# The next batch's attention, projection and second norm inside this batch's feed-forward

**Profile.** How to read it: one execution, slowest core, us unless ns; L and a number is a source line. 1 busy time by engine, 2 the same in 40 slices (tenths; PEclk the granted TensorE clock), 3 DMA queues, 4 the chain that set the end, 5 groups by cost and what they waited for, 6 DMA issues and landing times.

```text
span 2056.5 us, 24653 instructions
## 1 busy us (share of the span) xinstructions
PE 1724.4 (84%) x8088; PEld 734.5 (36%) x8088; DVE 766.5 (37%) x1416; ACT 677.6 (33%) x880; POOL 239.2 (12%) x194
## 2 busy tenths in 40 slices
PE   1543767879999877879999877889999888799998
PEld 1322322234444421234444321234444321244443
DVE  4999743342351234332351234331441243301101
ACT  2995343322223223322223233331223232322222
POOL 1000000121111100211111100111111101111111
PEclk8555857889999987889999986889999976899999
DMA  7784100012233220012232220022233220023332
GB/s 238 261 270 150 39 1 1 1 52 87 62 93 95 77 102 1 1 62 77 77 93 92 77 89 1 1 75 78 63 95 105 64 75 1 0 87 93 106 107 87
DMA packets 82406, 161.18 MB, mean 78 GB/s; under 512 B 13729, under 2 KB 32673, under 8 KB 82305
## 3 DMA queue, kind: packets, MB, share of 16 engines
q1 hardware_dynamic: 82304, 159.84, 24.3%
HBM read 130.45 MB, written 29.36 MB: 78 GB/s over the span
## 4 chain that ended last, share of the span: by engine, by line
PE 63%; issue 23%; DVE 8%; ACT 3%; POOL 2%; DVEq 1%; POOLq 1%; ACTq 0%; PEldq 0%
PE ringB L909 25%; PE ringO L919 6%; PE ringT L919 6%; PE ringO L836 4%; DVE pmx L1207 4%; PE ringO L839 4%; PE ringA L788 3%; PE ringA L758 2%; PE ringA L772 2%; PE ringB L821 2%; PE ringT L821 1%; ACT qkT L606 1%; PE ringA L731 1%; POOL ihl L460 1%; PE ringO L847 1%
## 5 line engine op out<-in xcount | busy, mean ns | idle before, releaser
L909 PE MATMUL ringB<-xT,wgu 128*128 128x512 f16 x3072 | 692.2, 382 | 3.5 <-ACT xT L644 3.5
L909 PEld LDWEIGHTS ringB<-xT,wgu 128*128 128x128 f16 x3072 | 302.3, 99 | 371.8 <-issue 14.7
L1297 DVE SCALAR_TENSOR_TENSOR it<-ringB,mu,gl 128x512 f32<-128x512 f32 x128 | 96.1, 751 | 797.0 <-PE ringB L909 796.2
L460 POOL TENSOR_TENSOR ihl<-it,ihl 128x512 f16<-128x512 f32 x128 | 159.6, 1247 | 1010.6 <-ACT ihl L663 1010.6
L1207 DVE TENSOR_REDUCE pmx<-ringA 128x32 f32<-128x512 f32 x256 | 167.0, 687 | 212.7 <-PE ringA L788 206.5
L659 ACT ACTIVATE gl<-ringB,dg 128x512 f32<-128x512 f32 x128 | 88.0, 687 | 406.5 <-PE ringB L909 406.3
L663 ACT ACTIVATE ihl<-it 128x512 f16<-128x512 f32 x128 | 80.6, 630 | 332.3 <-DVE it L1297 332.3
L919 PE MATMUL ringO<-wdn,ihl 128*128 128x512 f16 x768 | 186.7, 379 | 0.4 <-POOL ihl L460 0.4
L919 PE MATMUL ringT<-wdn,ihl 128*128 128x512 f16 x768 | 186.6, 379 | 0.0
L788 PE MATMUL ringA<-qkT 96*128 96x512 f16 x256 | 117.5, 484 | 78.4 <-DVE pmx L1207 78.3
L615 ACT ACTIVATE pe_exp<-ringB,exp_scale 128x1024 f32<-128x1024 f32 x64 | 71.2, 1113 | 165.3 <-PE ringB L821 165.2
(11 more groups left out here) (188 smaller groups left out, 1593.4 us busy)
## 6 DMA issues: line engine op xcount, KB each, us to landing
wgu<-wscratch SPq DMA_DIRECT2D x128, 512.0 KB, 3.9
wdn<-wscratch SPq DMA_DIRECT2D x128, 256.0 KB, 2.7
wscratch<-xnT SPq DMA_DIRECT2D x32, 512.0 KB, 3.0
wscratch<-xnT SPq DMA_DIRECT2D x32, 256.0 KB, 2.2
pe_exp<-L_ffn_gate_W_packed_dram SPq DMA_DIRECT2D x32, 128.0 KB, 2.7
pe_exp<-n_L_ffn_up_W_packed_dram SPq DMA_DIRECT2D x32, 128.0 KB, 2.8
xn<-in_x_dram SPq DMA_DIRECT2D x4, 1024.0 KB, 5.1
x_sb<-in_x_dram SPq DMA_DIRECT2D x4, 1024.0 KB, 5.4
```

The costliest lines, as they stand in the source:

```text
L460: pool.tensor_tensor(ihl[:, n, 1, :], it[:, n, :], ihl[:, n, 0, :], ALU.subtract).then_inc(s_il, 1)
L909: i = pe.matmul(ringB[:, m, :], w[:, wl, m, k, :], xT[:, xl, k, :], start=(k == 0 and e == 0), stop=(k == KT - 1 and e == 2))
L1297: dve.scalar_tensor_tensor(it[:, n, :], ringB[:, 1, :], mu[:, bass.ds(c, 1)], gl[:, n, :], ALU.mult, ALU.mult).then_inc(s_it, 1)
```

**Starting point.**

| what | value |
|---|---|
| time, median of three runs (lowest, highest) | 2052.24 us (2049.24, 2052.58) |
| time of the profiled execution | 2058.27 us |
| its span, first to last instruction | 2056.5 us |
| TensorE busy | 1724.4 us, 84% of the span |
| VectorE busy | 766.5 us, 37% |
| ScalarE busy | 677.6 us, 33% |
| GpSimd busy | 239.2 us, 12% |
| mean granted TensorE clock | 0.875 |

**Task.**

```python
x = x + tanh(g_xattn[0]) * xattn(layernorm(x), ctx_1024, ...)
x = x + tanh(g_ffn[0]) * ffn(layernorm(x), ...)

# xattn: q = ln(x @ Wq + bq); k, v from y[:, :-16]; k_dca, v_dca from y[:, -16:]
#        (softmax(q k) v + softmax(q k_dca) v_dca) @ Wo + bo
# ffn:   gate = x @ Wg.T; up = x @ Wu.T; out = (gelu_tanh(gate) * up) @ Wd.T
```

**Modification.** All work of batch b+1 up to its transposed, normalised input `xT` is cut into pieces and placed in the feed-forward of batch b. A chunk has six slots (`MIC`): two for gate, two for up, two for down, each followed by a piece of the next batch. The preparation takes three steps per chunk in chunks 0 to 11, the 16 attention steps (four heads by 128 keys each) take chunks 12 to 27, projection and second norm take chunks 28 to 30. The transposes into `xT` stand between the last down products of the batch. So that PSUM has room, the down product is no longer held in four banks over all chunks: after each group of four chunks, one tile of 128 tokens per chunk is computed over the four chunks in one bank (`down_bank`), and VectorE adds it into the sum `facc` in SBUF. The exponentials have two buffers in place of three, the score pairs share one pair of banks (two pairs for batch 0, which still goes alone), the maxima of the later groups one bank, and the Gelu's output one buffer. The second norm's transposes are in fp32, and the split into high and low part comes behind them. Several buffers now share memory (`vf` with `xn`, the attention's small ones with `cat`).

The diff, cut to its core:

```diff
+MIC = 6
+GC = 4
+NG = NC // GC
+IR = 2 * GC
...
+CH_TQ = CH_TK + H // 2 + 1
+SLOTS_N = CH_TQ + H // 2
...
+A0 = SLOTS_N // 3
+E0 = A0 - 2
+Z0 = A0 + STEPS
...
+AHEAD = ((0, 1, 3, 4), (0, 1, 2, 3, 4, 5), (0, 1, 2, 3, 4, 5), ())
...
+        facc = sb("facc", [P, TT, D], F32)
...
-        pe_exp = sb("pe_exp", [P, SLOTS, QD, S], F32)
+        pe_exp = sb("pe_exp", [P, R, QD, S], F32)
...
-        wdn = sb("wdn", [P, R, 2 * D], F16)
+        wdn = sb("wdn", [P, GC, 2 * D], F16)
...
+        vf = xn
...
+        def max_bank(b, m):
+            if m < QD * TT:
+                return (max_ring, ringO[:, 1, :])[m % R]
+            return ringA[:, m % R, :] if alone(b) else max_ring
+
+        def max_ahead(b, m):
+            return R if alone(b) or m < QD * TT else 1
+
+        def score_pair(b, p):
+            return (ringT, ringB)[p % R] if alone(b) else ringT
+
+        def score_ahead(b):
+            return R if alone(b) else 1
+
+        def wide(tt):
+            return (ringT[:, 0, :], ringT[:, 1, :], max_ring, ringO[:, 1, :])[tt]
...
+        def early(c, m):
+            if c == E0:
+                return range(2 * m, 2 * m + 2)
+            if c == E0 + 1 and m < 2:
+                return range(2 * MIC + 2 * m, 2 * MIC + 2 * m + 2)
+            return ()
+
+        def later(c, m):
+            s = c - A0
+            if not 0 <= s < STEPS - TT or m not in AHEAD[s % TT]:
+                return ()
+            return ((s // TT + 1) * QD * TT + sum(len(a) for a in AHEAD[:s % TT]) + AHEAD[s % TT].index(m),)
+
+        def quad_end(c):
+            return c >= A0 + TT and (c - A0) % TT == 0
...
+            def exps(b, s, i):
+                if i == 0 and s >= R:
+                    act.wait_ge(s_pv, b * PV_N + pv_done(s - R))
+                act.wait_ge(sb_full, b * SB_N + (2 * s + i + 1))
+                act.activation(pe_exp[:, s % R, 2 * i:2 * i + 2, :].rearrange("p j t -> p (j t)"),
+                               score_pair(b, 2 * s + i)[:, :, :].rearrange("p j t -> p (j t)"), ACT.Exp,
+                               scale=exp_scale[:, 0:1]).then_inc(sb_free, 1)
...
+            def side(b, c, m):
+                s = c - A0
+                if s < 0 and m % 2:
+                    prepare(b, 3 * c + m // 2)
+                if c == A0 - 1 and m >= 4:
+                    maxima(b, 0, m - 4)
+                if quad_end(c) and m in (1, 5):
+                    context(b, s // TT - 1, m // 5)
+                if 0 <= s < STEPS and m in (0, 2):
+                    exps(b, s, m // 2)
+                if 0 <= s < STEPS - TT and s % TT == TT - 1 and m in (4, 5):
+                    maxima(b, s // TT + 1, m - 4)
+
+            def turned2(b):
+                for tt in range(TT):
+                    act.wait_ge(t2_full, b * TT + (tt + 1))
+                    act.activation(xT[:, 0, :, tt * P:(tt + 1) * P], wide(tt).rearrange("p (k t) -> p k t", k=KT),
+                                   ACT.Copy).then_inc(s_xh, 1)
+
...
+            def gelu(b, c):
+                act.wait_ge(g_full, b * NC + (c + 1))
+                act.wait_ge(s_it, b * NC + (c + 1))
+                act.activation(gl[:, :], ringB[:, 0, :], ACT.Gelu_apprx_tanh, scale=dg[:, c:c + 1]).then_inc(g_free, 1)
+
+            def high2(b, c):
+                act.wait_ge(s_it, b * NC + (c + 2))
+                act.wait_ge(d_full, b * NC + (TT * (c // GC - 1) + IR))
+                act.activation(ihl[:, c % IR, 0, :], it[:, c % R, :], ACT.Copy).then_inc(s_ih, 1)
...
+                    if c > 0:
+                        high2(b, c - 1)
+                    for m in range(MIC):
+                        if m == 1:
+                            gelu(b, c)
+                        if not last:
+                            side(b + 1, c, m)
+                high2(b, NC - 1)
+                if not last:
+                    turned2(b + 1)
...
+            def scores(b, s, i):
+                q, k = s // TT, s % TT
+                pe.wait_ge(tm_free, b * TM_N + (2 * q + i + 1))
+                pe.wait_ge(sb_free, b * SB_N + (2 * s + i + 1 + R - score_ahead(b)))
+                for j in range(2):
+                    h = q * QD + 2 * i + j
+                    e = pe.matmul(score_pair(b, 2 * s + i)[:, j, :], kT[0:KW, h, k * P:(k + 1) * P], qT[0:KW, h, :],
+                                  start=True, stop=True)
+                e.then_inc(sb_full, 1)
...
+            def weigh(b, s):
+                q, k = s // TT, s % TT
+                pe.wait_ge(sb_free, b * SB_N + (2 * s + 2 + R))
+                if k == 0 and q > 0:
+                    pe.wait_ge(s_cx, b * CX_N + 2 * q)
...
+                for j in range(QD):
+                    h = q * QD + j
+                    pe.matmul(column(0, j), vf[:, k, h * HD:(h + 1) * HD], pe_exp[:, s % R, j, :],
+                              start=(k == 0), stop=(k == TT - 1))
+                for j in range(QD):
+                    e = pe.matmul(column(1, j), den_sum[:, k // (TT - 1), :], pe_exp[:, s % R, j, :],
+                                  start=(k == 0), stop=(k == TT - 1))
+                e.then_inc(s_pv, 1)
...
+            def side(b, c, m):
+                s = c - A0
+                if s < 0 and m % 2:
+                    prepare(b, 3 * c + m // 2)
+                for t in early(c, m):
+                    pe.wait_ge(pt_free, b * PT_N + (PT_Q + t // (2 * TT) + 1 + R))
+                    max_scores(b, t)
+                if c == A0 - 1 and m >= 4:
+                    turn_max(b, 0, m - 4)
+                if c == A0 and m == 0:
+                    pe.wait_ge(pt_free, b * PT_N + (PT_N + R))
+                if 0 <= s < STEPS and m in (0, 2):
+                    scores(b, s, m // 2)
+                if 0 < s <= STEPS and m == 1:
+                    weigh(b, s - 1)
+                if quad_end(c) and m == 4:
+                    weigh_dca(b, s // TT - 1)
+                for t in later(c, m):
+                    pe.wait_ge(tm_free, b * TM_N + 2 * (s // TT + 1))
+                    max_scores(b, t)
+                if 0 <= s < STEPS - TT and s % TT == TT - 1 and m in (3, 5):
+                    turn_max(b, s // TT + 1, m // 5)
+                if c == Z0 and m in (0, 2, 5):
+                    project(b, m // 2, range(NQ - 1))
+                if c == Z0 + 1 and m == 0:
+                    project(b, 3, range(NQ - 1))
+                if c == Z0 + 1 and m in (3, 5):
+                    for tt in (m - 3, m - 2):
+                        project(b, tt, (NQ - 1,))
+
+            def turn2(b):
+                for tt in range(TT):
+                    pe.wait_ge(s_l2n, b * TT + (tt + 1))
+                    v = xn[:, tt, :].rearrange("p (j c r) -> p j r c", j=2, r=2)
+                    for k in range(KT):
+                        i = pe.transpose(wide(tt)[:, k * P:(k + 1) * P], v[:, k // 2, k % 2, :], ident[:, :])
+                    i.then_inc(t2_full, 1)
...
+            def gate_up(b, c, m, part):
+                w = wgu[:, c % R, :].rearrange("p (l m k c) -> p l m k c", l=2, m=2, k=KT)
+                if part == 0:
+                    if m == 0:
+                        pe.wait_ge(s_loadg[c % R], b * (16 * NC // R) + (c // R) * 16 + 16)
+                        if c == 0:
+                            pe.wait_ge(s_xl2, b * TT + TT)
+                        pe.wait_ge(g_free, b * NC + (c + 1))
+                    else:
+                        pe.wait_ge(s_it, b * NC + (c + 1))
+                for k in range(2 * part, 2 * part + 2):
+                    for e, (wl, xl) in enumerate(((0, 0), (0, 1), (1, 0))):
+                        i = pe.matmul(ringB[:, m, :], w[:, wl, m, k, :], xT[:, xl, k, :],
+                                      start=(k == 0 and e == 0), stop=(k == KT - 1 and e == 2))
+                if part:
+                    i.then_inc(u_full if m else g_full, 1)
+
+            def down(b, g, tt, part):
+                if part == 0:
+                    pe.wait_ge(d_free, b * NC + (TT * g + tt + 1))
+                for f in range(2 * part, 2 * part + 2):
+                    c = GC * g + f
+                    if tt == 0:
+                        pe.wait_ge(s_loadd[f], b * (16 * NG) + g * 16 + 16)
+                        pe.wait_ge(s_il, b * NC + (c + 1 + R))
+                    for e, (il, wl) in enumerate(((0, 0), (0, 1), (1, 0))):
+                        i = pe.matmul(down_bank, ihl[:, c % IR, il, tt * P:(tt + 1) * P], wdn[:, f, wl * D:(wl + 1) * D],
+                                      start=(f == 0 and e == 0), stop=(f == GC - 1 and e == 2))
+                    if tt == TT - 1 and f < GC - 1:
+                        i.then_inc(s_wused, 1)
+                if part:
+                    i.then_inc(d_full, 1)
...
+                for c in range(NC):
+                    for m in range(MIC):
+                        if m < 4:
+                            gate_up(b, c, m // 2, m % 2)
+                        elif c >= GC:
```

(210 more changed lines are left out.)

479 lines of the change are left out of this document (112 added, 367 removed).

**Estimate beforehand.** TensorE was taken to bound the feed-forward but not the 154 us between feed-forwards. Some 70 us free per batch, less about 12 and 8 us, net 50 us, three times: about 150 us, giving 1900 us, range 1850 to 1970 us.

**After the run.** New time over old: 0.9013, so faster.

The changed kernel takes 1848.33 us (median of four runs, 1845.12 to 1852.45), the kernel before beside it 2051.06 us (2049.24 to 2052.58). The ratio is 0.9013, with a 95% interval of 0.8991 to 0.9035: faster by 203 us.

A forecast was written before the change was run, and what follows sets the result against it.

The forecast's parts named there:

- The mechanism: Between two feed-forwards: the attention's work moves into gaps of the feed-forward, where TensorE is the bound; some 70 us per batch come free.
- the gain per batch: Each of three overlapped batches: some 70 us come free, less border costs and new waits, net 50 us.
- The first attention still runs alone ... count as unchanged: First attention, before the first feed-forward: nothing covers it, so its time was counted as unchanged.
- 80 to 85 us: TensorE work at full clock in the 154 us between two feed-forwards, estimated at about 0.55 of them, still to be paid.
- some 20 us for borders and fixed orders: Per batch, charged against the gain: about 12 us at each border and about 8 us of new waits from fixed engine orders.
- That no product is taken away: Whole kernel: the change removes no TensorE product, only moves the 154 us between feed-forwards into the feed-forward's gaps.
- The strongest way to the other side: Every chunk: fixed orders stall TensorE at 78% busy, 47 us net loss per batch, about 2190 us; chance of slower 0.06.
- The last feed-forward unchanged: Last batch's feed-forward, 220 us in the prediction's window: it has nothing to cover, so it was counted as unchanged.
- The table loads off the path: Alternating Exp and Gelu on ScalarE: about two table loads of 1.28 us per chunk, for which ScalarE has room.

**Why the prediction was wrong, and where it was right.**

The forecast was faster by about 150 us, 1900 us with a range of 1850 to 1970 us; measured were 203 us, 1848.33 us, 1.7 us below the range. The mechanism was right. One term was left at zero that was not, and the gain per batch was put too small; either of the two put right alone would have brought the sum into the range. Sums of stretches are those of the two traces, whose spans differ by 211.6 us.

**The main cause of the gain: the attention lies inside the feed-forward.** With the attention, its projection and the second norm moved behind the feed-forward again, and all else of the change kept, the kernel took 1981.65 us: 133 of the 203 us come from the place of the attention, 44 us for each overlapped batch. Two things are in it, read from the first period of these two traces, which hold the same 1905 products. TensorE's idle time fell from 41.46 to 12.42 us, as its products now fill the time in which VectorE takes maxima and ScalarE exponentials. And its busy time fell from 397.24 to 379.18 us: the stretch that stood by itself had a granted clock of 0.86, the whole period now has 0.99. The Trainium skill, page "TensorE: Matmul & The Clock Gate", Part 1, says that the clock is either 1.2 or 2.4 GHz and follows how busy TensorE has been of late. The traces agree where it is busy 97% of the time, at 0.99, and in the old attentions, busy 74 to 80%, at 0.71 to 0.77; but the first attention of the changed kernel, busy 81%, has 0.92, so the busy share of a whole stretch does not give its clock.

The rest of the gain is not from the place. In the traces 33.0 us lie ahead of the first gate product, and 44 us, 15 us a batch, stay in the three periods even with the attention behind the feed-forward again, where the stretch between two feed-forwards takes 132.5 us instead of 152.65 us.

**The step that failed: "The first attention still runs alone ... count as unchanged".** It does run alone, but not as it did. Its order was changed with the rest: a score pair, the weighted sum of the step before, the second score pair, and the maxima spread between them, where before both pairs, a row of maxima and then the weighted sum followed one another. The first gate product came at 402.3 us instead of 435.3 us, 33 us that the sum held at zero; 2.6 of them lie ahead of the attention's first turned maxima, the rest from there to the gate product. With the first attention alone put back into its old order the kernel took 1874.62 us, 26.3 us more, and the first gate product came at 431.3 us. Of these 29 us in the trace 17.6 were busy time of the same products at a clock of 0.77 instead of 0.91, and 11.4 were idle. The order stands in the diff, and in the first attention of the kernel before the maxima alone held TensorE up for 12.0 us. With these 33 us the sum would have come to 1867 us, inside the range.

**The gain per batch was put too small: 50 us were forecast, 59.5 measured** (178.6 us over three periods). Counted as the forecast counted it, from the old stretch of 154 us between two feed-forwards, the work of the hidden stretch was sized well: "80 to 85 us" at full clock; the period's busy time less the feed-forward with preparation is 379.18 - 296.58 = 82.6 us. Too much was charged for new waits: some 20 us for borders and fixed orders, while all idle time of the new periods is 12.4 to 18.0 us, and the 7.9 us that TensorE lost to maxima inside the old feed-forward, which also went, were not counted. But the place alone did not pay more than forecast: with the rest of the change in both kernels it is worth 44 us a batch. The other 15 us come from the rest of the change, for which the sum had no term. That no product is taken away held but for 16 transposes a batch, about 2 us.

**The fixed orders did not bite.** The strongest way to the other side was that TensorE would stall inside every chunk as it did in the old attention, be busy 78% of the time, and the kernel take 2190 us. TensorE is busy 95.5 to 96.8% of the three periods. With every score product of the overlapped batches computed twice the kernel took 1889.36 us, 41.0 us more for 192 products, 0.214 us each: nothing but TensorE's own work sets the pace in the chunks that hold the attention.

**The last feed-forward unchanged: right.** It takes 257.0 us in both traces, although its down product now goes by groups through one bank and an addition on VectorE. The grouped product cost and gave nothing to see there; its use is that it frees the banks which the attention takes. **The table loads off the path: right.** In the first period ScalarE spends 46.2 us in 36 loads of 1.28 us and is busy 169.05 of 391.60 us, and none of TensorE's waits in it is for ScalarE.

What stays open: which move of the new order did most for the first attention, which of the other changes gives the 15 us a batch, and how much of the lower clock of an attention that stands by itself follows from its idle time; the two changed together whenever the attention was moved or reordered.

**What to carry to other kernels.**

A stage in which TensorE takes turns with other engines is worth more to hide than its idle time: its products can also run at a lower clock, here 397 us of busy time against 379 us for the same 1905 products of a period. To forecast such a change, take the stretch's length less its work at full clock, and then ask of every stage that "stays as it is" whether its order stays too. Where a stage can't be hidden, another order of its products, alternating them with those of the neighbouring step, is worth trying by itself: the first attention gained 26 us from its new order as a whole.

**What was not expected of the hardware.**

In the first stage, up to 180 us, where the weights are turned and both kernels do the same work (one buffer differs), the records give different clocks for the same work in the same time. A window of the kernel before, and then of the changed one:

```profile
90.00:120.00 30.00, 15.92 (x88) 9.29 (x86) 28.92 (x76) 30.00 (x43) 0.00 (x0) 0.50 0.84 272
```

```profile
90.00:120.00 30.00, 15.71 (x88) 9.47 (x88) 29.00 (x76) 30.00 (x43) 0.00 (x0) 1.00 0.82 274
```

At 0.50 and at 1.00 TensorE is busy 15.9 and 15.7 us with 88 products, and ScalarE is busy all the time. The mean durations of the products agree too: 307 and 308 ns for the transposes, 420 or 421 ns for the others. So in this stage the recorded clock does not tell how fast the products ran. Nor does it belong to the kernel: with the attention behind the feed-forward again, where the code up to the first gate product is that of the changed kernel, the record gives 0.50 here, and that product comes at 403.8 us instead of 402.3 us. The mean clock of the whole run (0.875 before, 0.979 after) is therefore no measure of the change: one execution of the changed kernel has 0.934 and takes 1845.12 us, another has 0.979 and takes 1846.68 us. From the first attention on the records can be used, as the durations go with them there: the score products for maxima in the first attention take 518 ns each at 0.71 and 390 ns at 0.92.
